# Moving the stride from the input to the output in VectorE's attention products and ScalarE's layout copies

**Profiler page.** How to read it: one execution, slowest core, us unless ns; L and a number is a source line. 1 busy time by engine, 2 the same in 40 slices (tenths; PEclk the granted TensorE clock), 3 DMA queues, 4 the chain that set the end, 5 groups by cost and what they waited for, 6 DMA issues and landing times. The chain is left out here.

```text
span 9114.9 us, 69707 instructions
## 1 busy us (share of the span) xinstructions
PE 2343.9 (26%) x13077; PEld 2142.2 (24%) x13077; DVE 4628.6 (51%) x13196; ACT 1753.0 (19%) x3814; POOL 5563.9 (61%) x5591
## 2 busy tenths in 40 slices
PE   2556777777776000003600000000010000000003
PEld 2456777777776000002300000000010000000003
DVE  5787777787777799995543333333341111001113
ACT  3552222222222366663200000000000000000000
POOL 0177776766767740004077777777757777777775
PEclk7765555555555555555755555555555555555555
DMA  5212222222221333332323333333321111111111
GB/s 198 12 42 64 85 76 74 75 74 74 86 74 61 117 130 139 136 129 94 119 81 93 92 92 91 92 92 90 93 48 33 27 27 27 22 27 27 27 27 36
DMA packets 367014, 684.42 MB, mean 75 GB/s; under 512 B 164576, under 2 KB 255390, under 8 KB 355774
## 3 DMA queue, kind: packets, MB, share of 16 engines
q1 hardware_dynamic: 161438, 444.92, 14.2%
q0 software_dynamic: 205344, 237.45, 10.7%
HBM read 404.40 MB, written 277.58 MB: 75 GB/s over the span
## 5 line engine op out<-in xcount | busy, mean ns | idle before, releaser
L1514 POOL DMA_INDIRECT got<-t_dram,ask x1664 | 1600.3, 962 | 711.6 <-issue 506.6
L731 POOL DMA_INDIRECT rec_dram<-recs,place x1664 | 1593.2, 957 | 646.1 <-issue 501.0
L1753 POOL DMA_INDIRECT got<-x3t_dram,ask x1664 | 1571.4, 944 | 555.1 <-issue 506.8
L860 PE MATMUL ps_fetch<-next_sb,lane_onehot_t 128*128 128x98 f32 x3328 | 1188.9, 460 | 584.6 <-issue 243.0
L1779 DVE TENSOR_TENSOR_SCAN scanned<-ps_same_d,scanned,got 128x64 f32<-128x64 f32 x832 | 203.9, 327 | 1876.2 <-DMA got<-x3t_dram,ask 1876.2
L1650 PE MATMUL ps_ts<-ident,fin 128*32 128x128 f32 x2 | 0.8, 397 | 4366.2 <-DVEq L1624 4366.2
L860 PEld LDWEIGHTS ps_fetch<-next_sb,lane_onehot_t 128*128 128x128 f32 x3328 | 908.0, 335 | 661.1 <-issue 640.7
L862 PE MATMUL ps_next<-next_sb,ident 128*128 128x98 f32 x3328 | 1056.6, 422 | 0.0
L1650 PEld LDWEIGHTS ps_ts<-ident,fin 128*32 128x32 f32 x2 | 0.2, 103 | 4367.2 <-DVEq L1624 4367.2
L862 PEld LDWEIGHTS ps_next<-next_sb,ident 128*128 128x128 f32 x3328 | 910.2, 334 | 0.0
L1668 ACT ACTIVATE carries_s<-ps_cs 128x512 f32<-128x512 f32 (+1 forms) x14 | 7.6, 544 | 4360.7 <-PE ps_cs L1660 4360.7
(11 more groups left out here) (337 smaller groups left out, 5788.0 us busy)
## 6 DMA issues: line engine op xcount, KB each, us to landing
s_dram<-scanned SPq DMA_DIRECT2D x52, 2176.0 KB
krow<-keyrow_dram SPq DMA_DIRECT2D x106, 512.0 KB, 6.3
lrow<-lorow_dram SPq DMA_DIRECT2D x106, 512.0 KB, 8.1
sq<-rec_dram SPq DMA_DIRECT2D x53, 640.0 KB, 8.4
xs_dram<-zeros_f SPq DMA_DIRECT2D x36, 832.0 KB, 19.5
x_starts<-xs_dram SPq DMA_DIRECT2D x104, 288.0 KB
rec_dram<-recs,place POOLq DMA_INDIRECT x1664
got<-t_dram,ask POOLq DMA_INDIRECT x1664, 2.6
```

The costliest lines, as they stand in the source:

```text
L731: pool.indirect_dma_start(out=m.rec, out_offset=bass.IndirectOffsetOnAxis(ap=place[h][:, t:t + 1], axis=0), in_=recs[h][:, t * REC:(t + 1) ...
L860: pe.matmul(ps_f[c][t % 2][:, 0:B], oat[h][c][:, t * P:(t + 1) * P], nxt[c][:, t % 2, :], start=True, stop=True).then_inc(s_fet[c], 1)
L1514: pool.indirect_dma_start(out=got[h][:, c * T1W:(c + 1) * T1W], out_offset=None, in_=corner_rows, in_offset=bass.IndirectOffsetOnAxis(ap=a ...
L1753: pool.indirect_dma_start(out=got[h][:, c * F:(c + 1) * F], out_offset=None, in_=m.x3t, in_offset=bass.IndirectOffsetOnAxis(ap=ask[h][:, c ...
```

**Timings so far.**

| | us |
|---|---|
| device time, median of 3 | 9115.48 (9113.51 to 9123.08) |
| profiled execution, its own time | 9116.78 |
| profiled execution, span of the trace | 9114.9 |
| VectorE busy in the span | 4628.6 |
| ScalarE busy in the span | 1753.0 |
| GpSimd busy in the span | 5563.9 |
| ranking stage, about 650 to 2935 us of the span | 2285.00 |
| attention stage, about 3055 to 4165 us of the span | 1110.00 |

**Task.**

```python
def _L0_gnn_ref(h, edge_index, w, fc_w, fc_b, bias):
    src, dst = (edge_index[0], edge_index[1])
    hp = jnp.einsum('nf,hfo->hno', h, w)
    a_src = jnp.einsum('hnf,f->hn', hp, w_src)
    a_dst = jnp.einsum('hnf,f->hn', hp, w_dst)
    e = jax.nn.leaky_relu(a_src[:, src] + a_dst[:, dst] + fc_b[0], negative_slope=0.2)
    seg_max = jax.ops.segment_max(e.T, src, num_segments=n)
    e = jnp.exp(e - seg_max.T[:, src])
    seg_sum = jax.ops.segment_sum(e.T, src, num_segments=n)
    att = e / seg_sum.T[:, src]
    msg = att[:, :, None] * hp[:, dst, :]
    agg = jax.vmap(lambda m: jax.ops.segment_sum(m, src, num_segments=n))(msg)
    return agg.mean(axis=0) + bias

x = _layernorm(x + _L0_gnn_ref(x, edge_index, L0_gnn_w, L0_gnn_fc_w, L0_gnn_fc_b, L0_gnn_bias), axis=-1)
x = _layernorm(x + _L1_gnn_ref(x, edge_attr_2, L1_gnn_weight, edge_index), axis=-1)
x = _layernorm(x + _L2_gnn_ref(edge_index, x, edge_weight), axis=-1)
x = _layernorm(x + _L3_gnn_ref(x, L3_gnn_W, L3_gnn_b, src, dst), axis=-1)
```

**Modification.** Four places change the order in which an operation walks its elements. Before, each reads its input with a stride and writes its output along the row. After, each reads along the row and writes with the stride. The operations, their number, their sizes and the tiles' layouts stay. In `turn` the write stride is 17 words; in `fill` it is 40 words; in the products it is 33 words, and the broadcast operand `p` now repeats one word along the inner dimension; in the copies of `run` it is 136 words.

```diff
--- before.py
+++ after.py
@@ -874,8 +874,8 @@
                 act.wait_ge(s_spread, it * 2 + (h + 1))
                 act.sem_inc(m.step_act, 1)
                 for c in range(lots):
-                    last = act.activation(turned(xin)[:, c, :, 1:S],
-                                          raw[:, c * T * T0W:(c + 1) * T * T0W].rearrange("p (t f) -> p f t", f=T0W), ACT.Copy)
+                    last = act.activation(turned(xin)[:, c, :, 1:S].rearrange("p f t -> p t f"),
+                                          raw[:, c * T * T0W:(c + 1) * T * T0W].rearrange("p (t f) -> p t f", f=T0W), ACT.Copy)
                 last.then_inc(s_rawfree, 1)
                 for c in range(lots):
                     column = (same[:, c, bass.ds((it * 2 + h) * T, T)] if lots == 2 else m.same[:, bass.ds((it * 2 + h) * T, T)])
@@ -889,7 +889,7 @@
                 act.sem_inc(m.step_act, 1)
                 rv = recs[h][:, :].rearrange("p (t w) -> p t w", w=REC)
                 for c in range(len(columns(chains))):
-                    last = act.activation(rv[:, c * T:(c + 1) * T, 4:REC], turned(xout)[:, c, :, 1:S].rearrange("p f t -> p t f"), ACT.Copy)
+                    last = act.activation(rv[:, c * T:(c + 1) * T, 4:REC].rearrange("p t f -> p f t"), turned(xout)[:, c, :, 1:S], ACT.Copy)
                 last.then_inc(s_filled, 1)
 
             def ranked(chains, turns, tiles):
@@ -1104,8 +1104,8 @@
                     dve.tensor_copy(cv[:, :, :, 0], cells(run[1 - h])[:, :, :, C])
                     dve.tensor_copy(cv[:, :, F, 1:W], heads(p[h], C))
                     for k in range(H):
-                        dve.tensor_tensor(cv[:, k, 0:F, 1:W], words(rec[h])[:, :, 4:4 + F].rearrange("p c f -> p f c"),
-                                          bcast(heads(p[h], C)[:, k, :], 1, F), ALU.mult)
+                        dve.tensor_tensor(cv[:, k, 0:F, 1:W].rearrange("p f c -> p c f"), words(rec[h])[:, :, 4:4 + F],
+                                          bcast(heads(p[h], C)[:, k, :], 2, F), ALU.mult)
                     dve.drain().then_inc(s_used, 1)
                     dve.wait_ge(s_decay, n + 1)
                     dve.wait_ge(s_done, n + 1)
@@ -1152,9 +1152,9 @@
                     s3 = sc[h][:, :].rearrange("p (c w) -> p c w", w=S0W)
                     rv = cells(run[h])
                     for k in range(H):
-                        act.activation(s3[:, :, k * F:(k + 1) * F], rv[:, k, 0:F, 1:W].rearrange("p f c -> p c f"), ACT.Copy)
-                    act.activation(s3[:, :, H * F:H * F + H], rv[:, :, F, 1:W].rearrange("p h c -> p c h"), ACT.Copy)
-                    act.activation(s3[:, :, H * F + H:S0W], heads(top[h], C).rearrange("p h c -> p c h"), ACT.Copy).then_inc(s_done, 1)
+                        act.activation(s3[:, :, k * F:(k + 1) * F].rearrange("p c f -> p f c"), rv[:, k, 0:F, 1:W], ACT.Copy)
+                    act.activation(s3[:, :, H * F:H * F + H].rearrange("p c h -> p h c"), rv[:, :, F, 1:W], ACT.Copy)
+                    act.activation(s3[:, :, H * F + H:S0W].rearrange("p c h -> p h c"), heads(top[h], C), ACT.Copy).then_inc(s_done, 1)
 
 
 def layer_norm(nc, m, dve, s_var, s_std, count, blocks):
```

**Forecast.** The prediction took VectorE to set the attention stage's pace, busy 1021.95 of 1110.00 us. It summed 195 us there and 30 us in the ranking stage to 225 us off 9115 us: 8890 us, range 8815 to 8965 us.

**After the run.** New time over old: 0.9969, so close to no change.

| | before | after |
|---|---|---|
| device time, median of 7 each, us | 9119.01 | 9090.29 |
| range, us | 9113.51 to 9123.08 | 9086.02 to 9092.05 |
| ratio, 95% interval | | 0.9969 (0.9957 to 0.9980) |
| span of the profiled execution, us | 9114.9 | 9090.2 |

A forecast was written before the change was run, and what follows sets the result against it.

The forecast's parts named there:

- the price of a strided write: VectorE and ScalarE: no worse than one element per cycle, from a stride of four words; product about 1.2 us, copy 1.0 us.
- The path through the attention stage: Attention stage: VectorE sets the pace, ScalarE's copies stay hidden beside the products; 195 us in all.
- VectorE's waits for the record loads: Attention stage: loads behind ScalarE's shortened copies start relatively earlier, so VectorE's little waiting may go; some 8 us of 195.
- That the products carry the gain: Attention stage, VectorE: four products lose 0.9 us each, 3.6 us per chunk, all on the path, 187 us in 52 chunks.
- The 30 us in the ranking stage: Ranking stage: ScalarE's 104 + 104 layout copies fall from about 1.2 to 0.65 us; GpSimd's 145.1 us wait caps the gain.
- The rival that came nearest: Changed operations: strided writes cost the same as strided reads, so nothing would move; chance of no change 0.1.
- That the kernel became faster: Whole kernel: device time falls, 225 us off 9115 us forecast; chance of faster 0.8.

**Why the prediction was wrong.**

The forecast was 225 us off 9115 us; the kernel gained 28.7 us (9119.01 to 9090.29, ratio 0.9969, 0.9957 to 0.9980).

**The main cause.** On both engines a write with a stride costs what a read with that stride costs, so the change moved the price from one side of each operation to the other instead of taking it away. Measured alone, on 128x1024 f32, VectorE's product takes 1989 ns with a read stride of 33 words, 1994 ns with a write stride of 33 words and 1225 ns with none; ScalarE's copy takes 2025, 2022 and 1056 ns. The 28.7 us that were gained come from the size of the stride: the products read the records with a stride of 40 words before (2136 ns alone) and write with a stride of 33 words after (1988 ns alone, in the kernel's own form). Over 208 products these 0.15 us make about 31 us, an estimate from the times measured alone.

**The step that failed: the price of a strided write.** The forecast read it from one row, a tensor-scalar operation of VectorE (one tensor and a constant) that writes 1664 elements every 4 words in 1.644 us. It called this no worse than one element per cycle, took the write for one without a price, and carried the time per element over to larger strides, to the two-input product and to ScalarE. The larger stride was not what broke it: tensor-scalar takes 1076 ns for 1024 elements at 4 words and 1096 ns at 33. The step to another operation and another engine was: already at 4 words the product takes 1971 ns and ScalarE's copy 2000 ns. And the row was not free of the price either. It should have been set against an operation of its own kind along the row, which the profile before has, with a constant added instead of a maximum taken:

```profile
L1541 DVE TENSOR_SCALAR sq<-cell 128x1664 f32<-128x1664 f32 x4 | 4.1, 1027 | 0.3
```

The write every 4 words took 1.60 times as long as this. Measured alone, tensor-scalar goes from 694 to 1076 ns between 1 and 4 words (1.55 times) and the product from 1225 to 1971 ns (1.61 times).

**What a strided element costs, an estimate from these times.** Two lengths along the row give the fixed part of one operation: about 0.16 us for the product (1225 ns for 1024 elements, 1792 ns for 1568) and for tensor-scalar (694 ns for 1024, 1027 ns for 1664), about 0.20 us on ScalarE (the copy's 1056 ns for 1024, the exponential's 3728 ns for 4224). Less that part, an element of the product's strided write takes 1.77 ns at 4 words, 1.79 ns at 33 and 1.94 ns at 40, and one of ScalarE's copy 1.76, 1.78 and 1.94 ns. The two engines pay the same. Tensor-scalar takes half of it, 0.89 ns at 4 words and 0.91 ns at 33, as it takes half of the product's time along the row (0.52 against 1.04 ns). With this factor of two the forecast's own row gives the product about 1.98 us at 4 words, where 1.97 us were measured. What sets the common price, and why the one-input operation pays half of it, no run here tests.

The Trainium skill's page "Advanced Engine Details and Errata", section "SBUF Cachelines", has 16-byte lines that want at least two hits each for full speed. The product agrees, on either side: written, it takes 1226 ns at 2 words, two hits to a line, and 1971 ns at 4 words, one hit; read, 1225 and 1968 ns. By that rule 33 and 40 words would cost alike; the product's read takes 1989 and 2136 ns, so there the measurement decides.

**The path through the attention stage: right but for one term.** The forecast said that VectorE sets the pace there and that 0.9 us off each of 208 products, with ScalarE's copies shortened beside them, would be worth 195 us. With products and copies that had no stride on either side (values transposed within their blocks), the products took 1217 ns, the copies 1040 ns, and the kernel 192 us less than before (0.9787, 0.9771 to 0.9803). The stage itself, from its first product to the copy that closes it, went from 1118.2 to 923.4 us. One term of the sum was not borne out: of the 195 us some 8 us were for VectorE's waits for the record loads, but its idle time before the logits, where it waits for them, was 36.4 us before and 35.9 us here. The products made up for it by giving 190.4 us of busy time (430.8 to 240.4) where 187 us had been counted.

**That the products carry the gain: right.** With the products alone changed the kernel took 24.7 us less than before (0.9972, 0.9962 to 0.9981), with the attention stage's copies alone changed it took the same (0.9999, 0.9989 to 1.0008).

**That VectorE would wait less for the loads behind the copies: wrong.** The load of the records is issued behind the store, and the store waits for ScalarE's copies. The copies hardly got shorter (415.3 to 398.4 us of busy time over the stage), the products shortened by more, and VectorE's wait for the loads rose from 35.2 to 39.5 us. With the products alone changed it rose to 49.2 us and took 14.0 us of the 39.5 us that the products gave. So the copies' part of the change, worth nothing by itself, gave back some of this wait: the stage took 1092.7 us with the products alone changed and 1086.9 us with the whole change, in one profiled execution of each.

**The 30 us in the ranking stage: absent.** The copy that turns the rows went from 1215 to 1181 ns (read stride 36 words, now write stride 17), the one that fills the records from 1179 to 1324 ns (read stride 17, now write stride 40), and GpSimd's wait for VectorE there went from 145.1 to 148.7 us. From its first scatter to its last the stage took 2238.1 us before and 2241.7 us after; in the executions with only the products or only the attention stage's copies changed, where the ranking stage is as before, it took 2239.4 and 2243.8 us. So nothing was gained there, and a loss of 3.6 us is within what such executions differ by.

**The rival that came nearest** was named in the forecast, that strided writes cost as much as strided reads; its outcome was to be no change, with a chance of 0.1. What it missed is that the sizes of the strides were traded as well, on the path 40 words for 33, off it 36 for 17, 17 for 40 and 33 for 136. That the kernel became faster, as the forecast held likely, is luck: the gain came from 33 words in place of 40, which the forecast had not weighed.

**What to carry to other kernels.**

When a stride is moved from the input to the output, take the price of the output's stride from a row of the same operation on the same engine, and set a row of another operation against that operation's own time along the row before it is called cheap: here 1.644 us for 1664 elements looked cheap beside a product and was 1.6 times the operation's own 1.027 us. What pays is a layout that removes the stride on both sides: here the price began between 2 and 4 words of f32, and 192 us hung on it, in a kernel that leaves each block's words transposed for what reads them. If a stride must stay, it goes to the side where its size is cheaper, which was worth 0.15 us of 2.1 us per product here.

**What the runs showed of the hardware.**

- Read and write are priced alike to within 10 ns at 33 and 40 words, for VectorE's product (1989 and 1994; 2136 and 2146 ns) and for ScalarE's copy (2025 and 2022; 2187 and 2187 ns).
- A stride of 40 words is dearer than 32, 33 or 136 words for VectorE's product (2146 ns against 1907, 1994 and 2002) and dearer than 33 or 136 words for ScalarE's copy (2187 against 2022 and 2034). The cause wasn't looked for.
- The two engines hardly disturb each other: the product takes 1988 ns with ScalarE at rest and 2028 ns beside its copies and the stores; without a stride it takes 1225 and 1217 ns.
- A strided element costs the same on both engines once each operation's fixed part (about 0.16 us for VectorE's product, 0.20 us for ScalarE's copy, estimates from two lengths each) is taken off: 1.79 and 1.78 ns at 33 words, 1.94 and 1.94 ns at 40. VectorE's tensor-scalar operation pays half, 0.91 ns at 33 words.
